# Attention of a hybrid model: the heads' copy and the output's bias and sum moved from VectorE to ScalarE and GpSimd

**Trace summary.** How to read it: one execution, slowest core, us unless ns; L and a number is a source line. 1 busy time by engine, 2 the same in 40 slices (tenths; PEclk the granted TensorE clock), 3 DMA queues, 4 the chain that set the end, 5 groups by cost and what they waited for, 6 DMA issues and landing times. The chain is left out here.

```text
span 5009.6 us, 95210 instructions
## 1 busy us (share of the span) xinstructions
PE 4104.4 (82%) x31332; PEld 2103.9 (42%) x31332; DVE 3343.5 (67%) x7848; ACT 2826.0 (56%) x5677; POOL 1992.6 (40%) x2605
## 2 busy tenths in 40 slices
PE   7399999899677777778869999986987688887697
PEld 4144444463122222225413233235973233333697
DVE  3388888646699999995459889861116777775112
ACT  7255555577555555556748777772325465555332
POOL 3000000002487887771221444445537045545452
PEclk9699999999899999999979999998999798888899
DMA  7522222102400000100253332324656333332566
GB/s 257 153 78 72 78 72 78 48 0 104 157 27 27 27 27 27 39 27 0 100 176 86 84 85 79 86 60 154 214 175 218 102 93 91 91 91 66 169 213 188
DMA packets 531081, 491.09 MB, mean 98 GB/s; under 512 B 160546, under 2 KB 468067, under 8 KB 530560
## 3 DMA queue, kind: packets, MB, share of 16 engines
q1 hardware_dynamic: 512496, 448.21, 30.2%
q0 software_dynamic: 18160, 37.42, 2.1%
HBM read 324.32 MB, written 161.09 MB: 97 GB/s over the span
## 5 line engine op out<-in xcount | busy, mean ns | idle before, releaser
L1560 ACT ACTIVATE p_probs<-p_t_ps 128x512 f32<-128x512 f32 (+1 forms) x2304 | 1149.2, 551 | 652.3 <-PE p_t_ps L1362 206.6
L1375 PE MATMUL p_o_ps<-p_probs,p_v_st 128*32 128x256 f32 (+3 forms) x8704 | 746.4, 417 | 6.7 <-ACT p_o_sb L1546 6.4
L1647 DVE TENSOR_REDUCE p_row_max<-p_s_ps 128x1 f32<-128x512 f32 x1024 | 644.6, 681 | 83.8 <-PE p_s_ps L1313 72.9
L2311 POOL TENSOR_TENSOR p_dbx<-p_dtx,p_b_sb 128x512 f32<-128x512 f32 x512 | 635.5, 1273 | 148.7 <-ACT p_b_sb L2210 143.7
L1344 PE MATMUL p_t_ps<-p_t_q,p_t_k 50*128 50x512 bf16 (+3 forms) x3072 | 526.1, 339 | 203.9 <-ACT p_probs L1560 118.8
L2353 DVE TENSOR_TENSOR_SCAN p_state<-p_da,p_dbx 128x1024 f32<-128x1024 f32 x256 | 583.8, 2280 | 45.1 <-POOL p_dbx L2311 18.5
L1313 PE MATMUL p_s_ps<-p_s_k,p_s_q 48*128 48x512 bf16 (+3 forms) x3072 | 496.4, 344 | 85.3 <-DVE p_row_max L1644 33.0
L1644 DVE CUSTOM_DVE_ANT_0 p_tried<-p_s_ps,c_mask_row 128x512 bf16<-128x512 f32 (+3 forms) x1024 | 449.9, 486 | 156.2 <-PE p_s_ps L1313 102.8
L1644 DVE CUSTOM_DVE_ANT_0 p_tried<-p_s_ps,p_s_bias 128x512 bf16<-128x512 f32 (+3 forms) x1024 | 449.6, 485 | 137.2 <-PE p_s_ps L1313 133.1
L1245 POOL TENSOR_TENSOR p_v_st<-p_v_raw,p_ones 128x128 f32<-128x128 f32 x192 | 87.5, 456 | 1119.2 <-PE p_o_ps L1375 1063.5
L2159 PE MATMUL p_y_ps<-p_prod,c_ident 128*128 128x512 f32 x1024 | 520.8, 633 | 3.4 <-DVE p_gated L2370 3.4
(11 more groups left out here) (298 smaller groups left out, 7170.6 us busy)
## 6 DMA issues: line engine op xcount, KB each, us to landing
p_wb<-in_w SPq DMA_DIRECT2D x142, 512.0 KB
p_s_q<-stack_q SPq DMA_DIRECT2D x384, 96.0 KB
p_s_k<-stack_k SPq DMA_DIRECT2D x384, 96.0 KB
p_t_q<-stack_q SPq DMA_DIRECT2D x384, 96.0 KB
p_t_k<-stack_k SPq DMA_DIRECT2D x384, 96.0 KB
mamba_inputs<-p_out SPq DMA_DIRECT2D x17, 1536.0 KB, 5.6
p_inp<-mamba_inputs SPq DMA_DIRECT2D x17, 1536.0 KB
p_raw<-routed_rows SPq DMA_DIRECT2D x142, 130.0 KB
```

What stands on the lines that cost most here:

```text
L1375: mm = pe.matmul(o_ps[32 * j:32 * j + 32, at:to], v_st[:, g % 2, c, j, :], probs[:, g % 2, j, place[c] + at - first:place[c] + to - first] ...
L1560: act.activation(exps, tile, ACT.Exp, scale=scale).then_inc(expd, 1)
L1647: read = dve.tensor_reduce(found, scores, X, ALU.max)
L2311: pool.tensor_tensor(dbx[:, n % R, half(h)], dtx[:, u, h], b_sb[:, n % RB], ALU.mult).then_inc(dbx_ready, 1)
```

**Old kernel.**

| what | before |
|---|---|
| device time, median of 3 | 5012.98 us |
| time of the profiled execution | 5011.59 us |
| its span | 5009.6 us |
| mean granted TensorE clock | 0.929 of full speed |
| TensorE busy | 4104.4 us (82%) |
| VectorE busy | 3343.5 us (67%) |
| ScalarE busy | 2826.0 us (56%) |
| GpSimd busy | 1992.6 us (40%) |
| L1560 ScalarE, all exponentials of the three attentions | 1149.2 us, 551 ns each |
| L1647 VectorE, row maxima of the second attention | 644.6 us, 681 ns each |
| L2311 GpSimd, a product of two 128x512 tiles (in the scan) | 1273 ns each |

**Task.**

```
scores = q @ k.T * scale (+ relative bias, + causal mask)
probs  = softmax(scores)
heads  = probs @ v                # [token, 16 heads x 8]
x      = x + heads @ WO + bO      # the third attention has no bO
```

**Change tried.** ScalarE now makes `o_cat`, the copy of the turned heads, in group 2, just behind its second exponential of that group; TensorE turned the heads at the end of group 1. ScalarE also reads the output projection, adds the bias on the way and writes the result into the same `o_cat`, just behind the second exponential of group 3. GpSimd then adds `o_cat` into `x`, after the values of group 3, and a new semaphore `x_added` tells when it has. The next block's copy into `o_cat` and GpSimd's own copy for the router wait for it. In the first attention GpSimd's loop over the blocks is written out. The last block of each attention still goes through VectorE as before.

```diff
@@ attend, GpSimd
+            def add(m):
+                pool.wait_ge(misc_read, use_no(m + 1, 2, "WO") + 1)
+                pool.tensor_tensor(tok(x, m), tok(x, m), o_cat[:, :], ALU.add).then_inc(x_added, 1)
+
             if not rt:
-                with pool.Fori(0, NB) as b:
+                for b in range(NB):
                     for g in range(4):
                         values(b, g)
+                    if b >= 1:
+                        add(b - 1)
                 return
...
-            def stage_x(m, added, read):
-                pool.wait_ge(misc_read, added + 1)
+            def stage_x(m, read):
+                pool.wait_ge(x_added, m + 1)
...
                 if b >= 1:
-                    stage_x(b - 1, use_no(b, 2, "WO"), use_no(b, 0, "RB") if b >= 2 else None)
+                    add(b - 1)
+                    stage_x(b - 1, use_no(b, 0, "RB") if b >= 2 else None)
@@ attend, ScalarE
+            def gather(no, m):
+                act.wait_ge(misc_mm, no + 1)
+                if m >= 1:
+                    act.wait_ge(x_added, m)
+                act.activation(o_cat[:, :], misc[:, :], ACT.Copy).then_inc(misc_read, 1)
+
+            def biased_out(no):
+                act.wait_ge(misc_mm, no + 1)
+                act.activation(o_cat[:, :], misc[:, :], ACT.Identity, bias=w["bo"]).then_inc(misc_read, 1)
...
                     at = NTILE * pair + i
+                    if r == 1 and at == 0 and g == 2 and started >= 6:
+                        gather(use_no(b, 1, "BT"), b - 1)
+                    if r == 1 and at == 0 and g == 3 and started >= 7:
+                        biased_out(use_no(b, 2, "WO"))
@@ attend, VectorE
             def gather(no):
                 dve.wait_ge(misc_mm, no + 1)
+                dve.wait_ge(x_added, NB - 1)
                 dve.tensor_copy(o_cat[:, :], misc[:, :]).then_inc(misc_read, 1)
...
-                    if at == misc_at["WO"] and g == 2 and started >= 4:
-                        add(use_no(b, g, "WO"), b - 1)
-                    if at == misc_at["BT"] and g == 1 and started >= 4:
-                        gather(use_no(b, g, "BT"))
```

More of the change, by code:

```diff
@@ L1115, in attend @@
         inverted = ph.sem("inverted")
+        x_added = ph.sem("x_added")
         block = ph.block()
```

**Effect.** The edit hardly moved the run time (+0.24%).

The changed kernel takes 5025.66 us in the median of 16 runs (5020.68 to 5034.79), the kernel before 5013.75 us in the median of 16 runs beside them (5009.65 to 5021.83). The ratio is 1.0024, with a 95% interval of 1.0016 to 1.0032. The change made the kernel slower by some 12 us.

A forecast was written before the change was run, and what follows sets the result against it. TensorE, 91% busy in the first two attention stages, was taken as the bound, held up by VectorE in the first and ScalarE in the third. Savings of 11 + 8 - 6 = 13 us gave 5000 us, range 4972 to 5025.

The forecast's parts named there:

- a relief of 19 us in the first two attentions: VectorE's copy and output sum, 1.43 us a block, taken away: 11 us saved in the first attention, 8 us in the second.
- a charge of 6 us in the third: Third attention: new passes stand between exponentials TensorE waits for; a third of 1.18 us a block, 16 x 0.4 = 6 us.
- the charge for ScalarE's passes: ScalarE's two passes over 128x512, 591 ns each, 1.18 us a block; charged to the time only in the third attention, 6 us.
- the relief to a third: Second attention: a third of VectorE's 1.43 us a block comes out, as later exponentials give some back; 16 x 0.5 = 8 us.
- The judgement that about half of VectorE's time comes out: First attention, where TensorE waits for VectorE's bias sum: half of 1.43 us a block comes out, 16 x 0.7 = 11 us.
- The other side: Shared PSUM bank, every stage: ScalarE reads late, 0.3 us net per pass, 96 passes, 29 us, 5042 us; chance of slower 0.22.
- Off the path, as forecast: GpSimd's one sum a block: left out of the estimate, as GpSimd is often idle and the result is wanted a group later.

**Why the prediction was wrong.**

The forecast was 5000 us (4972 to 5025), from a relief of 19 us in the first two attentions and a charge of 6 us in the third. The time was 5025.66 us, on the other side of the kernel before.

**The main cause.** Each of ScalarE's two new passes stands ahead of the third exponential of a group and puts it off, and TensorE needs the PSUM bank that this exponential empties. In the third attention TensorE came from the second to the third score tile of a group in 1.52 us before and in 1.85 us after, in the first in 2.27 us before and in 2.61 and 2.71 us after (medians of 13 blocks). Two constant passes a block, of 617 to 642 ns each, added to ScalarE in the kernel before with nothing else changed, cost 25 us (ratio 1.0050, 1.0036 to 1.0063). With VectorE's two pieces cut from 512 to 16 columns and nothing added, VectorE's relief alone returned 13.5 us (0.9973, 0.9963 to 0.9982). The difference, 11.5 us, is what the change cost, 12 us.

**The term that failed: the charge for ScalarE's passes, 6 us in all where they cost 25 us.** More than half of that miss is the first attention. The prediction charged nothing there, because ScalarE was busy for only 386 of 740 us and TensorE's waits named VectorE. The passes alone made that stage 12.0 us longer, more than the relief returned there (8.8 us). The time from one group's turn of the row maxima to the next, in the two groups that hold the passes, grew from 12.59 to 12.97 us and from 11.45 to 11.83 us. ScalarE's spare time in that stage lies between tiles that TensorE has not finished. Behind the second exponential of a group it has little: in the trace before, one group's first exponential (646.31 us), an evacuation (646.85), the second exponential (647.32) and the third (647.84, 0.48 us long) follow each other without a gap, and TensorE starts the tile that needs the third one's bank at 648.58 us, 0.26 us after its end. With a constant pass of 617 ns in between, the third exponential starts 0.52 us later, and the tile follows its end by 0.11 us. So 0.15 of the 0.52 us is absorbed and 0.37 us reaches TensorE; 0.37 us is what the step between tiles grew by, and 0.38 us the intervals. A busy share of 52% said nothing on that place.

**The charge in the other two.** In the third attention a third of 1.18 us a block was charged, 6 us. The place was right and the size too small: each of the two passes alone put TensorE off by 0.35 us or a little more, and the two intervals with them grew by 0.37 us each, 11.1 us over 15 blocks. The whole stage was only 5.3 us longer in that trace, but there three of 14 intervals from group 1 to group 2 were long ones with the clock at its lower level for about 4 us, where the kernel before had seven of 14; whether that is more than chance, no run shows. In the second, the prediction had lowered the relief to a third for the exponentials' sake, 8 us net. There the tile trailed the third exponential's end by 0.54 and 0.66 us, so nearly the whole 0.52 us was absorbed: the same two intervals grew by 0.11 and 0.00 us, 1.7 us in all (3.0 us over the stage). The stage with ScalarE the busiest (587 of 750 us) paid least for the passes.

**The relief.** The forecast took 11 us in the first attention and 8 us in the second, and counted 16 blocks where the change covers 15. The relief alone returned 13.5 us in the whole kernel: 8.8 and 6.0 us in these two stages, and 2.0 us in the third, for which nothing was taken; the 6.0 and 2.0 us are single stretches that vary by some us from trace to trace. The judgement that about half of VectorE's time comes out where VectorE holds TensorE up was sound: of 752 ns of output sum, 0.34 us came out of the interval that holds it in the first attention (12.59 to 12.25 us).

**The other side was named, with the wrong wait.** The prediction put the danger at the shared bank, which ScalarE would read late, 5042 us in all. TensorE's weight load does wait for it: the turns of the row maxima sat behind a ScalarE pass 84 times in the changed kernel and never before. But their idle time grew only from 112.9 to 118.4 us over 192 turns, and the tile behind them had to wait for the exponential in any case. With the passes alone, where VectorE empties the bank as before, the step from the second to the third tile of the third attention was 1.87 us, no shorter than the changed kernel's 1.85 us. With VectorE's relief and the constant passes together, and the bank left to VectorE, the kernel took 1.0033 (1.0020 to 1.0045) of the kernel before, no less than the changed one.

**Off the path, as forecast.** GpSimd's sum cut from 1269 to 221 ns changed nothing: 1.0026 (1.0013 to 1.0039).

**It is the length of the pass.** With ScalarE's two passes cut to 16 columns in the changed kernel, in the same places and with every wait kept, the time was 0.9977 (0.9968 to 0.9986) of the kernel before.

The Trainium skill says in "PSUM — Partial Sum Buffer", section "Engine vs sequencer instructions", that the queues of ScalarE, VectorE and GpSimd are strictly first in, first out. The traces agree: in the changed kernel the exponential before the copy starts at 4300.77 us, the copy at 4301.24 us and the exponential behind it at 4301.72 us, though by its records TensorE had finished that one's score tile by 4300.99 us, before the copy began.

What stays open is small. The second attention gained 6.0 us by the relief and lost 3.0 us by the passes, each alone, which sums to 3 us less, and with both together it had 3.1 us less; but the changed kernel has 3.3 us more there. Of these 6.4 us some 1 us is the biased pass, which is longer than the constant one that stood for it (702 against 642 ns: 11.94 against 11.88 us in the interval that holds it, over 15 blocks), and 5.1 us lie in the irregular intervals from group 1 to group 2 of the blocks. Two of the changed kernel's 14, of 14.25 and 13.55 us, have 3.4 us each at the lower granted clock; the kernel with both edits has at most 0.6 us of it in any of them, and none is over 12.2 us. That points to the clock of a single trace, but whether the change has a part in it no run shows. The third attention is the other way round by 3.1 us, and the changed kernel with GpSimd's sum cut to 16 columns, otherwise the same, had 3.5 us more there than the changed kernel itself.

**What to carry to other kernels.**

Ask of an engine that is to take over work not how busy it is, but what stands behind the new piece in its queue at that place, and how much slack the consumer of that next piece has. A piece of 0.6 us pushed the next exponential by 0.5 us. Where its consumer had 0.15 us of slack, 0.35 us or more reached TensorE every time, in stages with ScalarE 52% and 60% busy; where it had 0.4 us or more, under 0.1 us did, in a stage with ScalarE 78% busy. Relief and charge are each measured alone by a kernel that shrinks the one or adds the other, and here the two added up to the result within the intervals. And a stage's length in one trace is a poor measure of a few us where the clock changes within it: the intervals that hold the changed pieces were the better one.

**What the runs showed of the hardware that was not expected.**

The per-partition bias cost time on ScalarE. A pass over 128x512 from PSUM to SBUF took 616 ns with a constant bias (third attention), 680 ns with a per-partition bias in the first attention and 702 ns in the second. The copy without a bias took 617, 586 and 616 ns in the same three. So the per-partition bias added 94 and 86 ns, and a constant one nothing. These are the changed kernel's rows by tile, the biased pass (L1567) in the three attentions and then the copy (L1562) in the first and second; the three numbers are the least, the median and the most.

```profile
L1567 ACT ACTIVATE p_o_cat<-p_misc,c_l_b x15: 678/680/680, 316.7 to 983.9; 128x512 f32<-128x512 f32 x15
L1567 ACT ACTIVATE p_o_cat<-p_misc,c_mla_b x15: 702/702/702, 2694.3 to 3375.7; 128x512 f32<-128x512 f32 x15
L1567 ACT ACTIVATE p_o_cat<-p_misc x15: 616/616/617, 4005.6 to 4622.6; 128x512 f32<-128x512 f32 x15
...
L1562 ACT ACTIVATE p_o_cat<-p_misc x15: 583/586/587, 304.1 to 971.7; 128x512 f32<-128x512 f32 x15
L1562 ACT ACTIVATE p_o_cat<-p_misc x15: 614/616/617, 2682.4 to 3364.5; 128x512 f32<-128x512 f32 x15
```

The Trainium skill, "ScalarE: Activation LUTs", section "Rules for kernel authors", gives about 0.3 us for an instruction with such a bias and 0.83 ns for an element, which makes an estimate of 0.72 us for 512 columns; the traces have 680 and 702 ns. The 22 ns between the first two attentions are not the bias: the copy is 30 ns shorter in the first attention too, and a constant pass 25 ns (617 against 642). Why, no run here shows.

The length of the pass counted beside its place. In the first attention, where there was 0.15 us of slack, the copy of 586 ns put TensorE's next tile off by 0.34 us and the biased pass of 680 ns by 0.44 us, the 0.09 us between them in full. In the second, where there was 0.4 us or more, passes of 616 and 702 ns put it off by 0.06 and 0.03 us.
